# Edge product as one fp32 matmul per tile in place of three fp32r matmuls

### Which function is being tuned?

```python
src, dst = (edge_index[0], edge_index[1])
m_in = jnp.concatenate([h[src], edge_attr], axis=1)      # 512 + 128 columns
m = jax.nn.relu(m_in @ W1.T + b1) @ W2.T + b2
agg = jax.ops.segment_sum(m, dst, num_segments=h.shape[0])
```

### Which lines change?

`eaT_hi` and `eaT_lo` become one fp32 tile `eaT`, `W1b_hi` and `W1b_lo` one fp32 tile `W1b`. ScalarE's copy out of PSUM stays; VectorE's subtraction goes, and so does the semaphore step through it: TensorE waits for ScalarE's copy. The three fp32r matmuls of a tile become one fp32 matmul. The loop of the last tile is changed likewise.

```diff
             def multiply_edges(n):
-                hi, lo = eaT_hi[n % MB], eaT_lo[n % MB]
-                pe.wait_ge(S["ea_lo"], n + 1)
+                pe.wait_ge(S["ea_made"], n + 1)
                 if n >= 2:
                     pe.wait_ge(S["q_used"], n - 1)
                 for j in range(2):
-                    o, e = psQ[n % 2][:, j * D:(j + 1) * D], slice(j * P, (j + 1) * P)
-                    pe.matmul(o, hi[:, e], W1b_hi[:, :], start=True, stop=False)
-                    pe.matmul(o, hi[:, e], W1b_lo[:, :], start=False, stop=False)
-                    last = pe.matmul(o, lo[:, e], W1b_hi[:, :], start=False, stop=True)
+                    last = pe.matmul(psQ[n % 2][:, j * D:(j + 1) * D], eaT[n % MB][:, j * P:(j + 1) * P], W1b[:, :],
+                                     start=True, stop=True)
                 last.then_inc(S["q_done"], 1)
...
-                act.activation(eaT_hi[n % MB][:, :], psT[n % 2][:, 0:2 * P], ACT.Copy).then_inc(S["ea_hi"], 1)
+                act.activation(eaT[n % MB][:, :], psT[n % 2][:, 0:2 * P], ACT.Copy).then_inc(S["ea_made"], 1)
...
-            def lo_of_edges(n):
-                dve.wait_ge(S["ea_hi"], n + 1)
-                if n >= MB:
-                    dve.wait_ge(S["q_done"], n - MB + 1)
-                dve.tensor_tensor(eaT_lo[n % MB][:, :], psT[n % 2][:, 0:2 * P], eaT_hi[n % MB][:, :].bitcast(f32),
-                                  ALU.subtract).then_inc(S["ea_lo"], 1)
...
             for n in range(NPAIR):
                 add_gathered(n)
                 if n:
                     lo_of_messages(n - 1)
-                if n + 3 < NPAIR:
-                    lo_of_edges(n + 3)
```

More of the change, by code:

```diff
@@ L132, in build_gnn @@
         w1b_at = misc.at
-        W1b_hi = misc("W1b_hi", [P, D], f32r)
-        W1b_lo = misc("W1b_lo", [P, D], f32r)
+        W1b = misc("W1b", [P, D], f32)
+        misc("W1b_room", [P, D], f32)
         W1b_done = Part(w1b_at, 4 * KB)
@@ L156, in build_gnn @@
                 for s in "AB"}
-        slot["E"] = (W1b_hi, W1b_lo)
         stage = part(10 * KB)("stage", [P, KC, D + ED], f32)
@@ L208, in build_gnn @@
         ea = [edge(f"ea{j}", [P, 2, ED], f32) for j in range(EB)]
-        eaT_hi = [edge(f"eaT_hi{j}", [P, 2 * P], f32r) for j in range(MB)]
-        eaT_lo = [edge(f"eaT_lo{j}", [P, 2 * P], f32r) for j in range(MB)]
+        eaT = [edge(f"eaT{j}", [P, 2 * P], f32) for j in range(MB)]
         hot = [edge(f"hot{j}", [P, 2 * P], f32r) for j in range(MB)]
@@ L267, in build_gnn @@
             u_lo u_whole sums_made
-            ea_T ea_hi ea_lo q_done q_used m_hi m_lo apart_made hot_made summed racc_zero
+            ea_T ea_made q_done q_used m_hi m_lo apart_made hot_made summed racc_zero
             R_out R_T R_added RT_hi RT_lo diag_made cntb_done cntb_out agg_done agg_f agg_hi agg_lo
-            x_ea x_idx x_gathered x_T x_hi x_lo x_q x_add x_m_hi x_m_lo x_hot x_summed x_R_out x_R_T x_R_added
+            x_ea x_idx x_gathered x_T x_hi x_q x_add x_m_hi x_m_lo x_hot x_summed x_R_out x_R_T x_R_added
             r_done r_sum r_made n_done n_hn n_mul n_bias n_sum n_made z_done z_sum z_gate z_diff z_mul
@@ L523, in hi_part @@
                 elif name == "W1b":
-                    o = W1b_hi[:, :]
+                    o = W1b[:, :]
                 else:
@@ L703, in _ @@
                     act.wait_ge(S["x_T"], v + 2)
-                    act.activation(eaT_hi[XM][:, 0:P], psT[XT][:, 0:P], ACT.Copy).then_inc(S["x_hi"], 1)
+                    act.activation(eaT[XM][:, 0:P], psT[XT][:, 0:P], ACT.Copy).then_inc(S["x_hi"], 1)
                     act.wait_ge(S["x_add"], v + 1)
@@ L861, in lo_part @@
                 dve.wait_ge(S["tr_hi"], j + 1)
+                if name == "W1b":
+                    dve.sem_inc(S["tr_lo"], 1)
+                    return
                 if name in ("h", "g", "h2"):
                     hi, lo = (t[:, k, :] for t in (hT_hi, hT_lo))
-                elif name == "W1b":
-                    hi, lo = W1b_hi[:, :], W1b_lo[:, :]
                 else:
@@ L1053, in _ @@
                 lo_part("ih_r", k)
-            lo_of_edges(0)
-            lo_of_edges(1)
-            lo_of_edges(2)
             for n in range(NPAIR):
@@ L1078, in _ @@
                                       ALU.add, ALU.is_equal).then_inc(S["x_hot"], 1)
-                    dve.wait_ge(S["x_hi"], v + 1)
-                    dve.tensor_tensor(eaT_lo[XM][:, 0:P], psT[XT][:, 0:P], eaT_hi[XM][:, 0:P].bitcast(f32),
-                                      ALU.subtract).then_inc(S["x_lo"], 1)
                     dve.wait_ge(S["x_q"], v + 1)
@@ L1336, in transpose_edges @@
                 if n >= 2:
-                    pe.wait_ge(S["ea_lo"], n - 1)
+                    pe.wait_ge(S["ea_made"], n - 1)
                 for j in range(2):
@@ L1416, in _ @@
             rest = Rest(pe)
-            pe.wait_ge(S["ea_lo"], NPAIR - 1)
+            pe.wait_ge(S["ea_made"], NPAIR - 1)
             pe.wait_ge(S["q_used"], NPAIR - 1)
@@ L1423, in _ @@
                     pe.transpose(psT[XT][:, 0:P], ea[XE][:, 0, :], ident[:, :]).then_inc(S["x_T"], 1)
[L1424 to L1427, removed]
+                    pe.wait_ge(S["x_hi"], v + 1)
+                    pe.matmul(XQ, eaT[XM][:, 0:P], W1b[:, :], start=True, stop=True).then_inc(S["x_q"], 1)
                     pe.wait_ge(S["x_m_lo"], v + 1)
```

### What does the profiler show before the change?

How to read it: one execution, slowest core, us unless ns; L and a number is a source line. 1 busy time by engine, 2 the same in 40 slices (tenths; PEclk the granted TensorE clock), 3 DMA queues, 4 the chain that set the end, 5 groups by cost and what they waited for, 6 DMA issues and landing times.

```text
span 881.6 us, 15169 instructions
## 1 busy us (share of the span) xinstructions
PE 826.4 (94%) x5349; PEld 686.1 (78%) x5349; DVE 573.4 (65%) x1033; ACT 329.0 (37%) x677; POOL 252.4 (29%) x241
## 2 busy tenths in 40 slices
PE   2999999999999999897899999999968999999994
PEld 1989999888888888786688777777746888788883
DVE  4889999354224244466799999999944521232587
ACT  2521212312113100142698888888833321211110
POOL 2000000000000000134777777777700000244453
PEclk9999999999999999999899999999967999999997
DMA  6201001001001121067988888888710110110244
GB/s 209 48 0 49 1 0 49 1 1 48 1 1 59 38 68 52 28 212 260 290 247 245 244 247 237 247 248 238 229 35 25 49 48 0 48 48 20 65 143 129
DMA packets 56582, 92.71 MB, mean 105 GB/s; under 512 B 6132, under 2 KB 27880, under 8 KB 56526
## 3 DMA queue, kind: packets, MB, share of 16 engines
q0 software_dynamic: 13360, 43.79, 17.0%
q1 hardware_dynamic: 37598, 37.82, 13.7%
q10 hardware_dynamic: 5568, 10.36, 3.3%
HBM read 81.53 MB, written 10.42 MB: 104 GB/s over the span
## 4 chain that ended last, share of the span: by engine, by line
PE 66%; DVE 11%; POOL 11%; issue 8%; DMA 3%; DVEq 1%; ACT 1%; SPq 0%; ACTq 0%; POOLq 0%
PE ps L1228 35%; PE ps L1261 13%; POOL gathered L465 10%; PE ps L1302 5%; PE ps L1301 5%; DVE m_lo L1001 3%; PE ps L1221 3%; DVE gathered L994 3%; DMA gathered<-p_table,srcI 1%; DMA p_table<-va 1%; PE ps L1266 1%; PE ps L1255 1%; DVE Racc L1012 1%; PE ps L1363 1%; PE ps L1362 1%
## 5 line engine op out<-in xcount | busy, mean ns | idle before, releaser
L465 POOL DMA_INDIRECT gathered<-p_table,srcI x166 | 172.8, 1041 | 59.4 <-issue 50.0
L453 POOL TENSOR_TENSOR xt<-x,h 128x512 f32<-128x512 f32 x10 | 13.2, 1324 | 382.7 <-ACT h L621 382.7
L1261 PE MATMUL ps<-hot_dst,hot_src 128*128 128x128 f16 x1830 | 115.1, 221 | 5.1 <-DVE hot_src L885 5.1
L1261 PEld LDWEIGHTS ps<-hot_dst,hot_src 128*128 128x128 f16 x1830 | 104.3, 98 | 10.5 <-DVE hot_src L885 8.9
L994 DVE TENSOR_TENSOR gathered<-ps,gathered 128x1024 f32<-128x1024 f32 x83 | 100.5, 1211 | 2.2 <-DMA gathered<-p_table,srcI 2.2
L1001 DVE SCALAR_TENSOR_TENSOR m_lo<-gathered,m_hi 128x1024 fp32r<-128x1024 f32 x83 | 100.6, 1212 | 0.0
L885 DVE TENSOR_SCALAR hot_src<-iota,srcF 128x1280 f16<-128x1280 f16 x183 | 100.1, 547 | 0.0
L641 ACT ACTIVATE m_hi<-gathered 128x1024 fp32r<-128x1024 f32 x83 | 88.0, 1061 | 30.7 <-DVE gathered L994 30.4
L1302 PE MATMUL ps<-u_lo,AT_r 128*128 128x512 f32 x200 | 77.8, 389 | 0.0
L1301 PE MATMUL ps<-u_hi,AT_r 128*128 128x512 f32 x200 | 77.8, 389 | 0.0
L1349 PE MATMUL ps<-W1b_hi,eaT_hi 128*128 128x512 f32 x166 | 73.1, 440 | 1.1 <-DVE eaT_lo L988 0.8
(11 more groups left out here) (263 smaller groups left out, 1696.2 us busy)
## 6 DMA issues: line engine op xcount, KB each, us to landing
ea<-in_edge_attr SPq DMA_DIRECT2D x83, 128.0 KB, 3.6
stage<-in_L_gnn_W_ih SPq DMA_DIRECT2D x3, 1024.0 KB, 5.2
stage<-in_L_gnn_W_hh SPq DMA_DIRECT2D x3, 1024.0 KB, 5.9
gathered<-p_table,srcI POOLq DMA_INDIRECT x166, 4.1
h_stash<-h ACTq DMA_DIRECT2D x10, 256.0 KB, 4.1
p_table<-va ACTq DMA_DIRECT2D x10, 256.0 KB, 4.1
xh_stash<-xt SPq DMA_DIRECT2D x10, 256.0 KB, 8.9
te<-h_stash SPq DMA_DIRECT2D x10, 256.0 KB, 2.9
```

What stands on the lines that cost most here:

```text
L465: pool.indirect_dma_start(out=gathered[b][:, j * D:(j + 1) * D], out_offset=None, in_=p_table[:, :], in_offset=bass.IndirectOffsetOnAxis(a ...
L1261: pe.matmul(A[:, s * P:(s + 1) * P], hot_src[j][:, s * P:(s + 1) * P], hot_dst[j][:, :], start=False, stop=False)
```

### What were the times without the change?

| What | Value |
|---|---|
| Time, median of 3 runs | 883.26 us (882.53 to 883.46) |
| Profiled execution: time, span | 883.44 us, 881.6 us |
| Busy: PE, PEld, DVE, ACT, POOL | 826.4, 686.1, 573.4, 329.0, 252.4 us |
| L1349, L1350, L1351, edge product, mean of a matmul record (166 each) | 440, 400, 400 ns |
| L994, L1001, VectorE add and remainder of the messages (83 each) | 1211, 1212 ns |
| L988, VectorE remainder of one pair's transposed attributes | 0.41 us |
| L465, GpSimd gather (166) | 1041 ns |
| TensorE's first edge product to its last in the pair loop | about 419 to 642 us |

### Faster or slower?

The edit cost 2.3% of the run time.

The changed kernel takes 902.86 us (median of 4 runs, 899.49 to 906.01) against 882.89 us before: a ratio of 1.0227, 95% interval 1.0186 to 1.0267. It is slower by 20 us.

The account below looks back on a forecast made before the run. The prediction took TensorE to bound the edge stage: 83 pairs at 2.88 us (239) plus 6 for windows, 245 us against 224, with under 1 us saved in the last tile's loop; about 905 us, between 897 and 914.

Parts of the forecast that it names:

- TensorE's price: Edge stage: a 512-column fp32 matmul takes 0.85 to 0.90 us against 0.69, adding 0.31 to 0.40 us a pair on TensorE.
- the sum: Edge stage: 83 pairs at 2.88 us plus 6 us for 14 windows give 245 us, 21 to 22 more than 224.
- the 2.88 of the sum: Edge stage: TensorE's us a pair used in the forecast, from its range of 2.85 to 2.94; 83 times it is 239.
- GpSimd's 2.60 would still stand: Edge stage: gathers stay at 2.60 us a pair, so taking 0.33 us off VectorE brings at most the windows' 8 us.
- TensorE becomes the one engine that sets the stage; nothing waits in its place: Edge stage: TensorE alone limits at 2.85 to 2.94 us a pair; copy and add run a pair or more ahead.
- The number: Whole kernel: forecast time of 905 us, between 897 and 914, with the edge stage 21 to 22 us longer.
- The way to the other side: Edge stage: fp32 matmul costs two 0.23 us passes, TensorE below 2.1 us a pair, GpSimd alone limits: 875 us; faster 0.06.

### Why the time came out at 902.86 us and the prediction's 905 held for half of its reason

The main cause is double: each half of the change is enough, by itself, to lose most of the 20 us. The fp32 matmul needs 0.85 us a tile on TensorE against 0.69 for three fp32r passes; with the gathers freed (VectorE's remainder of the messages made an instruction with a single input) the kernel with it took 898.57 us, against 875.65 for the same kernel with three fp32r passes. And taking VectorE's subtraction away, after which GpSimd's gathers are held longer behind another VectorE instruction, took 901.57 us at the old price on TensorE; with a single pass on TensorE it took 903.15 us. The limits are the larger of two and don't add up. In the changed kernel TensorE's price is the larger part. From the 11th pair's edge product to the 83rd's it took 216.4 us, the kernel before 192.9, and the fp32 kernel with the gathers freed 210.7: 17.8 of the 23.5 us are there with the gathers freed, and 5.7 come with the gathers. These are one execution each; of the whole times, 902.86 and 898.57 us, the intervals of the ratios overlap.

**TensorE's price: right.** The prediction took the one small fp32 matmul of the kernel, 128 columns in 0.22 us, for a 512-column one of 0.85 to 0.90 us, and TensorE's pair to rise from 2.54 to between 2.85 and 2.94 us. Measured: 0.85 us and 2.86 us, and 0.44 us a window against 0.45 forecast. This carried the sum. (Its own 0.85 to 0.90 gives 2.86 to 2.96 us a pair and not 2.85 to 2.94; the 2.88 of the sum hardly moves.)

**"GpSimd's 2.60 would still stand": wrong.** The prediction held that taking the subtraction off VectorE would bring little, as GpSimd would go on at 2.60 us a pair, and allowed no loss for it. It read these 2.60 us as GpSimd's own price, since its gathers followed each other with nothing but issue time between. They do, but an instruction's span can hold a wait. A gather that isn't held takes 0.95 us and 0.30 of issue, so a pair is 2.50; the rest was a hold by VectorE. And it doesn't stand: with the subtraction away and three passes on TensorE a pair took 2.97 us, with one pass 3.02.

**"TensorE becomes the one engine that sets the stage; nothing waits in its place": half right.** Of the 72 distances from the 11th pair's edge product to the 83rd's, 46 are TensorE's own: the same, to 0.03 us, as in the kernel with the gathers freed. In the other 26 it lost 5.7 us to a second limit. VectorE's add waits 42.4 us for gathers to land, and the chain of waits through the stage is gathers and their issue. The edge product may run up to two pairs ahead of the add, so TensorE can keep its pace while the gathers fall behind: from the 40th to the 53rd pair its products came 2.96 us apart, windows included, and the adds 3.06. After that TensorE too came late.

**The number: partly luck.** The sum forecast 21 to 22 us more for the stage, all of it TensorE's. From the first edge product to the 83rd pair's the kernel before took 222.3 us, the fp32 kernel with the gathers freed 240.8 and the changed kernel 246.4: some 18.5 us of TensorE's price and 5.6 that the sum did not have. (The profiled execution of the changed kernel is its slowest, 906.01 us, and outside this part it took 1.6 us less than the kernel before.) And 903.15 us, with a single pass on TensorE, lies as near to 905.

**The way to the other side: wrong as well.** The prediction named 875 us if the fp32 matmul cost TensorE less than the three passes, with GpSimd setting the stage. With an edge product of one 0.23 us pass a tile the kernel took 903.15 us. A cheaper matmul by itself would not have made this change faster.

The mechanism of the second limit: a gather on GpSimd that starts while VectorE runs its remainder of the messages, which reads two tensors in SBUF, ends only 0.82 us after that instruction. Before, VectorE was never idle between 440 and 640 us, its 2.60 us a pair with the subtraction in it set the rhythm, and most pairs lost 0.09 us to the hold. Without the subtraction VectorE is faster than the gathers (2.27 us a pair by its instructions), so its add starts when a gather lands and not by its own rhythm, and the remainder behind it falls on a gather of a later pair. In the changed kernel's trace one turn of that loop reads: a gather ends at 564.04, its rows have landed when the add starts at 567.06, the remainder runs from 568.21 to 569.43, and the gather that it holds, two pairs later, ends at 570.24. That is 6.20 us for two pairs, or 3.10 a pair. The hold is shown by the one swap that removes it: with the remainder made a reduction of the same length (1209 ns) with one input, three passes and no subtraction took 875.65 us in place of 901.57, and the mean gather 957 ns in place of 1180. The swap changes more than the inputs: the reduction is another operation and writes one column in place of 1024. The wide write alone is not it, as VectorE's add writes 1024 columns to SBUF too and holds no gather; the second SBUF input and the kind of operation were not told apart by a run. What throws the engines out of step in the first place is not shown either: the kernel with three passes and no subtraction ran some 40 us in step before it slipped.

The Trainium skill, page "SBUF — State Buffer", section "Who interferes with whom", states that a VectorE instruction with two SBUF inputs contends with a GpSimd instruction that reads SBUF, and that one with at most one SBUF input, outside the 2-port performance modes, does not. The traces agree: the gather, which reads its row numbers from an SBUF tile, is held by the two-input remainder (1.27, 1.76 and 1.33 us in a row) and not by the add, whose other input is PSUM (0.95 us), nor by the reduction (0.95 us).

### What carries over to other kernels?

Where engines look level, ask of each whether its spans are its own price or hold a wait for a neighbour: look for a shortest case (here a gather of 0.95 us) and for ends that follow another engine's by a fixed distance (0.82 us). Taking work off an engine can take away a rhythm that kept others out of its way; relief alone, tried as a change by itself, tells that from the price of what replaces the work. Here removing the subtraction paid only where the hold was removed with it: 875.65 us. That kernel leaves the remainders out, so that a kernel which computes them can be as fast is not shown.

### What did the hardware show that was not expected?

An indirect gather on GpSimd that starts during a two-input fp32 instruction of 1.21 us on VectorE is held until that ends: of 166 gathers 66 took over 1.1 us in the changed kernel and 14 in the kernel before, and all of them but the first of each run ended 0.81 to 0.83 us after such an instruction. A gather that started 0.13 us before its end, or 0.26 us before its start, was not held (0.95 us). The profile shows this as GpSimd's busy time (172.8 us before, 198.9 after, 158.8 without the two-input instruction), not as a wait.
